# Attention of a fused kernel in bursts of four units, with the mask added to the bias by GpSimd for both query blocks

**Trace summary.** The page is one execution under the profiler, slowest core; times in us unless marked ns, Lnnn a source line. Parts: engine busy times, 40 slices in busy tenths (PEclk is TensorE's granted clock), DMA queues, the critical chain, the costliest instruction groups (busy, mean ns, idle before and its releaser), DMA issues. The chain is left out here.

```text
span 970.4 us, 19878 instructions
## 1 busy us (share of the span) xinstructions
PE 873.9 (90%) x6453; PEld 688.7 (71%) x6454; DVE 651.1 (67%) x2153; ACT 582.9 (60%) x1250; POOL 483.7 (50%) x480
## 2 busy tenths in 40 slices
PE   3769889788579999999999999999999599999996
PEld 2657677667356766666666667666676499999996
DVE  4267999988637777677677776777777445555542
ACT  2046556555137677766777766777667366666662
POOL 1134666666564634555445645446451155555553
PEclk9999999899969999999999999999999799999999
DMA  8500111000074364444545444544431000000000
GB/s 280 177 30 26 45 37 40 32 24 24 1 233 137 127 188 135 153 152 122 170 143 172 141 134 141 177 146 133 151 127 43 1 11 22 22 22 22 22 22 33
DMA packets 89994, 92.65 MB, mean 95 GB/s; under 512 B 7532, under 2 KB 85268, under 8 KB 89780
## 3 DMA queue, kind: packets, MB, share of 16 engines
q1 hardware_dynamic: 87860, 87.36, 28.4%
q10 hardware_dynamic: 1728, 3.15, 1.0%
q0 software_dynamic: 320, 1.05, 0.3%
HBM read 87.32 MB, written 4.23 MB: 94 GB/s over the span
## 5 line engine op out<-in xcount | busy, mean ns | idle before, releaser
L1206 DVE CUSTOM_DVE_ANT_0 b_prob<-ps,b_bias 128x256 f32<-128x256 f32 x512 | 195.4, 419 | 92.0 <-PE ps L999 91.2
L1102 ACT ACTIVATE b_prob<-b_prob,b_lowest 128x256 f32<-128x256 f32 x512 | 226.2, 502 | 3.2 <-DVE b_lowest L1206 3.2
L1294 POOL TENSOR_TENSOR b_bias<-b_bias,b_mask_sum 128x1024 f32<-128x1024 f32 x64 | 150.7, 2383 | 71.5 <-DMA b_bias<-in_fside_Bx16xSxS 42.9
L1010 PE MATMUL ps<-ident,b_prob 128*128 128x128 f32 x1024 | 164.5, 284 | 0.6 <-DVE b_pT L1215 0.5
L1010 PEld LDWEIGHTS ps<-ident,b_prob 128*128 128x128 f32 x1024 | 112.0, 141 | 64.9 <-ACT b_prob L1102 33.4
L1110 ACT ACTIVATE b_pT<-ps 128x512 f32<-128x512 f32 x128 | 76.2, 595 | 85.2 <-PE ps L1010 85.2
L999 PE MATMUL ps<-b_k_apart,b_q 32*128 32x512 f32 x768 | 124.0, 427 | 0.9 <-DVE b_lowest L1206 0.9
L1284 POOL TENSOR_SCALAR b_k_apart<-b_k,b_of_pair 128x512 fp32r<-128x512 f32 x64 | 43.1, 694 | 151.3 <-DVE b_k L1171 151.3
L999 PEld LDWEIGHTS ps<-b_k_apart,b_q 32*128 32x128 f32 x768 | 62.3, 184 | 44.9 <-issue 32.7
L1215 DVE COPY b_pT<-ps 128x512 f32<-128x512 f32 x128 | 86.7, 678 | 1.5 <-PE ps L1010 1.5
L379 PE MATMUL ps<-c_h_part,w_ff 128*128 128x256 f32 x256 | 74.1, 289 | 0.8 <-DVE c_h_part L1447 0.8
(11 more groups left out here) (204 smaller groups left out, 2093.6 us busy)
## 6 DMA issues: line engine op xcount, KB each, us to landing
b_bias<-in_fside_Bx16xSxS SPq DMA_DIRECT2D x64, 1024.0 KB, 5.3
x_lane<-in_x SPq DMA_DIRECT2D x16, 256.0 KB, 2.7
out<-c_rot SPq DMA_DIRECT2D x16, 256.0 KB, 2.1
a_ada<-ada_scratch ACTq DMA_DIRECT2D x12, 256.0 KB, 3.1
b_ff_raw<-in_ff SPq DMA_DIRECT2D x8, 256.0 KB, 5.2
rows<-in_rows SPq DMA_DIRECT2D x1, 1152.0 KB, 12.2
p_w<-in_L_cond_W SPq DMA_DIRECT2D x1, 1024.0 KB, 9.4
w_sr_w<-in_sr_w SPq DMA_DIRECT2D x2, 512.0 KB, 7.9
```

Of the source, the lines that this page charges most:

```text
L1010: last = pe.transpose(ps[:, T_BANK + x % 2, j * P:(j + 1) * P], prob[:, x % NP_, j * P:(j + 1) * P], t["ident"][:, :])
L1102: act.activation(prob[:, r, j * S:(j + 1) * S], prob[:, r, j * S:(j + 1) * S], ACT.Exp, bias=lowest[:, r, j:j + 1], scale=-1.0).then_inc(e ...
L1206: dve.tensor_tensor_reduce(prob[:, r, j * S:(j + 1) * S], ps[:, S_BANK + x % SB, j * S:(j + 1) * S], bias[:, u // GU, 2 * (pair % 2) + j, ...
L1294: pool.tensor_tensor(bias[:, g, :, 1, :], bias[:, g, :, 1, :], mask_sum[l][:, :].rearrange("p (o s) -> p o s", o=1).to_broadcast([P, GH, S ...
```

**Starting point.**

| What | Value |
|---|---|
| Median of three runs | 973.09 us |
| Profiled execution, time | 972.13 us |
| Profiled execution, span | 970.4 us |
| TensorE matmul busy, share of the span | 873.9 us, 90% |
| VectorE busy | 651.1 us, 67% |
| ScalarE busy | 582.9 us, 60% |
| GpSimd busy | 483.7 us, 50% |
| Data moved by DMA | 92.65 MB |

**Task.**

```python
x = _ln(src) * (1.0 + scale) + shift
q = (x @ Wq + bq).reshape(B, S, N_HEAD, HEAD_DIM).transpose(0, 2, 1, 3)
k = (x @ Wk + bk).reshape(B, S, N_HEAD, HEAD_DIM).transpose(0, 2, 1, 3)
v = (x @ Wv + bv).reshape(B, S, N_HEAD, HEAD_DIM).transpose(0, 2, 1, 3)
scores = jnp.einsum('bhqd,bhkd->bhqk', q / math.sqrt(HEAD_DIM), k)
scores = scores + attention_bias
scores = jnp.where(src_mask, -jnp.inf, scores.astype(jnp.float32))
probs = jax.nn.softmax(scores, axis=-1).astype(v.dtype)
ctx = jnp.einsum('bhqk,bhkd->bhqd', probs, v)
ctx = ctx.transpose(0, 2, 1, 3).reshape(B, S, D)
x = x + (ctx @ Wo + bo)
h = _ln(x) * g2 + beta2
ff = _gelu2(h @ W1 + b1) @ W2 + b2
return x + ff
```

**Modification.** A burst is four units: the four head pairs that lie in the four row tiles of 32 rows of TensorE, all for one query block. TensorE makes the scores of a burst together, 12 matmuls in four row tiles, into four banks instead of two units into three banks; it waits until all four units of the burst before are evicted. The mask matmuls of block 0 go away, and GpSimd adds the mask to the bias for both blocks, in two additions of 128 x 1024 a burst. The probabilities are applied burst by burst, with 128 columns a matmul and twice as many matmuls; the context is transposed back burst by burst in the free half of the bank of its values. All projections, and the transposes ahead of them, use one bank. The orders within the slots of all engines are written anew; the bias transfers stay at 1 MB each, now eight heads of one query block. Here is the core of the diff.

```diff
-
     w, vecs, rows = t["w"], t["vecs"], t["rows"]
     UNITS = NH // 2 * TC
-    GH = 4
-    GROUPS = NH // GH
-    GU = UNITS // GROUPS
+    BU = 4
+    BURSTS = UNITS // BU
+    BH = 2 * BU
     VT = 32
-    HALVES = 2
-    SCORES, BIAS, EXPS, TURNS, PARTS = 5, 4, 3, 2, 1
     PAIRS = B // LANES
-    TURN = LANES * UNITS
-    SB = 3
-    S_BANK, T_BANK, V_BANK, X_BANK = 0, 3, 5, 6
+    S_BANK, T_BANK, V_BANK, X_BANK = 0, 4, 6, 7
...
         k_part = sb("b_k", [P, DC, 2, S], F32R)
         k_apart = [sb(f"b_k_apart{l}", [P, DC, 2, 2, S], F32R) for l in range(LANES)]
         v_tile = [sb(f"b_v{l}", [P, TC, NH, VT]) for l in range(LANES)]
-        bias = sb("b_bias", [P, GROUPS, GH, TC, S])
+        bias = sb("b_bias", [P, BURSTS, BH, S])
         mask8 = [sb(f"b_mask8{l}", [P, TC, S], U8) for l in range(LANES)]
-
-        mask = [sb(f"b_mask{l}", [P, S], BF16) for l in range(LANES)]
-        mask_sum = [sb(f"b_mask_sum{l}", [P, S]) for l in range(LANES)]
-        masked = sb("b_masked", [P, P], BF16)
+        mask_sum = [sb(f"b_mask_sum{l}", [P, TC, S]) for l in range(LANES)]
         head_rows = sb("b_head_rows", [P, 8])
         of_pair = sb("b_of_pair", [P, 2])
         NP_ = 4
         prob = sb("b_prob", [P, NP_, 2 * S])
         lowest = sb("b_lowest", [P, NP_, 2])
...
-            def scores(i, x):
-
-                l = x // UNITS % LANES
-                if x % UNITS == 0:
-                    pe.wait_ge(q["mask"], seq(i, x))
-                    pe.wait_ge(q["q_lo"], seq(i, x))
-                if x % 8 == 0:
-                    pe.wait_ge(k_ready, x // 8 + 1)
-                if x + 2 > SB:
-                    pe.wait_ge(scored, 2 * (x + 2 - SB))
-                both = [(heads((x + e) % UNITS), ps[:, S_BANK + (x + e) % SB, :]) for e in range(2)]
-                for (_pair, c), out_ in both:
-                    if c == 0:
-                        pe.matmul(out_, masked[:, :],
-                                  mask[l][:, :].rearrange("p (o s) -> p o s", o=1).to_broadcast([P, 2, S]),
...
+            def scores(y):
+
+                b, m, c = burst_of(y)
+                l = b % LANES
+                if y % BURSTS == 0:
+                    pe.wait_ge(q["q_lo"], b + 1)
+                if c == 0:
+                    pe.wait_ge(k_ready, DC * b + m + 1)
+                if y:
+                    pe.wait_ge(scored, 2 * BU * y)
                 for s, (qh, kh) in enumerate(((0, 0), (0, 1), (1, 0))):
-                    for (pair, c), out_ in both:
-                        row = pair % 4 * 2 * HD
-                        last = pe.matmul(out_, q_part[l][row:row + 2 * HD, qh, pair // 4, c * P:(c + 1) * P],
-                                         k_apart[l][row:row + 2 * HD, pair // 4, kh, :, :].rearrange("p j s -> p (j s)"),
-                                         start=(c != 0 and s == 0), stop=(s == 2))
+                    for e in range(BU):
+                        row = e * 2 * HD
+                        last = pe.matmul(ps[:, S_BANK + e, :], q_part[l][row:row + 2 * HD, qh, m, c * P:(c + 1) * P],
+                                         k_apart[l][row:row + 2 * HD, m, kh, :, :].rearrange("p j s -> p (j s)"),
+                                         start=(s == 0), stop=(s == 2))
                         if s == 2:
                             last.then_inc(score_mm, 1)
...
-            def apply(i, x):
-
-                g, l = x // GU, x // UNITS % LANES
-                pe.wait_ge(q["v_in"], seq(i, x))
-                if g:
-                    pe.wait_ge(half_out, g)
-                for done in copied:
-                    pe.wait_ge(done, (x + 1) // 2)
-                at_ = g % 2 * S
-                for kc in range(TC):
-                    for h in range(GH):
-                        pair = (g * GH + h) // 2
-                        last = pe.matmul(ps[h * VT:(h + 1) * VT, V_BANK, at_:at_ + S],
-                                         v_tile[l][:, kc, g % GROUPS * GH + h, :],
-                                         pT[:, pair % NPT, h % 2 * TC + kc, :, :].rearrange("p c q -> p (c q)"),
-                                         start=(kc == 0), stop=(kc == TC - 1))
+            def apply(y):
+
+                b, m, _c = burst_of(y)
+                if y % BURSTS == 0:
+                    pe.wait_ge(q["v_in"], b + 1)
+                if y:
+                    pe.wait_ge(normed, y)
+                for unit_done in copied:
+                    pe.wait_ge(unit_done, BU // 2 * (y + 1))
+                for g in range(2):
+                    for kc in range(TC):
+                        for h in range(4):
+                            head = 4 * g + h
+                            last = pe.matmul(ps[h * VT:(h + 1) * VT, V_BANK, g * P:(g + 1) * P],
+                                             v_tile[b % LANES][:, kc, m * BH + head, :],
+                                             pT[:, (BU * y + head // 2) % NPT, head % 2 * TC + kc, :],
+                                             start=(kc == 0), stop=(kc == TC - 1))
                 last.then_inc(applied, 1)
 
...
+            def turn_back(y):
+
+                pe.wait_ge(ctx_out, y + 1)
+                for g in range(2):
+                    last = pe.transpose(ps[:, V_BANK, (2 + g) * P:(3 + g) * P], ctxT[:, g * P:(g + 1) * P], t["ident"][:, :])
+                last.then_inc(ctx_back, 1)
 
             for what in (turn_x, queries, keys, values):
-                what(0, 0)
-            pe.wait_ge(once, 2 * LANES + 2)
-            run_slots(pe, slot)
+                what(0)
+            pe.wait_ge(once, ONCE)
+            for k in SLOTS:
+                if k % BU == 0 and in_units(k + BU):
+                    scores(k // BU + 1)
+                y = burst_after(k, BU + 1)
+                if y is not None:
+                    turn_back(y)
+                for when, what, which in ((0, turn_x, proj), (2, queries, proj), (4, keys, proj), (6, turn_ctx, done),
+                                          (8, output, done), (10, values, proj)):
+                    b = which(k, when)
+                    if b is not None:
+                        what(b)
+                if in_units(k + 2):
+                    turn(k + 2)
+                y = burst_after(k, BU - 1)
+                if y is not None:
+                    apply(y)
 
...
-            def add_bias(i, x):
-
-                u = x % UNITS
-                pair, c = heads(u)
+            def add_bias(x):
+
+                y, e = x // BU, x % BU
+                b, m, c = burst_of(y)
                 r = x % NP_
-                dve.wait_ge(score_mm, at(i, x))
-                if u % GU == 0:
-                    dve.wait_ge(bias_in[u // GU], 16 * seq(i, x))
-                if u % GU == 2:
-                    dve.wait_ge(bias_masked, GROUPS * (LANES * i + x // UNITS) + (u // GU + 1))
+                dve.wait_ge(score_mm, x + 1)
+                if e == 0:
+                    dve.wait_ge(bias_in[y % BURSTS], 16 * (b + 1))
+                    dve.wait_ge(bias_masked, y + 1)
                 if x >= NP_:
                     dve.wait_ge(turned, x - NP_ + 1)
                 for j in range(2):
-                    dve.tensor_tensor_reduce(prob[:, r, j * S:(j + 1) * S], ps[:, S_BANK + x % SB, j * S:(j + 1) * S],
-                                             bias[:, u // GU, 2 * (pair % 2) + j, c, :], -1.0, 3.0e38, ALU.add, ALU.min,
+                    dve.tensor_tensor_reduce(prob[:, r, j * S:(j + 1) * S], ps[:, S_BANK + e, j * S:(j + 1) * S],
+                                             bias[:, y % BURSTS, 2 * e + j, :], -1.0, 3.0e38, ALU.add, ALU.min,
                                              lowest[:, r, j:j + 1]).then_inc(scored, 1)
 
...
+            for k in SLOTS:
+                y = burst_after(k, BU + 2)
+                if y is not None:
+                    norm(y)
+                if in_units(k + 4) and k % BU:
+                    add_bias(k + 4)
+                for when, what, which in ((1, x_low, proj), (3, q_low, proj), (5, k_low, proj), (7, ctx_low, done),
+                                          (9, residual, done), (11, v_whole, proj)):
+                    b = which(k, when)
+                    if b is not None:
+                        what(b)
+                if in_units(k + 1) and (k + 1) % 2 == 1:
+                    copy_turned(k + 1)
+                if in_units(k + 4) and k % BU == 0:
+                    add_bias(k + 4)
+                y = burst_after(k, BU + 1)
+                if y is not None:
+                    sums(y)
 
...
-            def mask_bits(i, l):
-                wait_apart(pool, mask_in[l], 16 * i + 16)
-                pool.tensor_copy(mask[l][:, :], mask8[l][:, 0, :])
-                pool.tensor_scalar(mask_sum[l][:, :], mask8[l][:, 1, :], MASKED, 0.0, ALU.mult, ALU.add).then_inc(q["mask"], 1)
-
...
-                for l in range(LANES):
-                    n = LANES * i + (l + 1)
-
-                    if i:
```

(223 more changed lines are left out.)

209 lines of the change are left out of this document (50 added, 159 removed).

**Outcome.** Change in run time: -3.5%.

The changed kernel takes 939.03 us, the median of four runs (936.65 to 941.28), against 973.08 us: a ratio of 0.9646 with a 95% interval of 0.9622 to 0.9671, or 34 us less. The forecast was 933 us, between 903 and 968.

A forecast was written before the change was run, and what follows sets the result against it. The prediction took TensorE, busy 118.69 of 120 us, as the bound: about 3.1 us less work a batch, 50 us over 16 batches, less 10 us for waits, leaves a 40 us gain, so 933 us, range 903 to 968.

The forecast's parts named there:

- 50 us of work: TensorE in the attention: net work saved, 2.3 to 3.9 us a batch, about 3.1, or 50 us over 16 batches.
- Mask matmuls: TensorE, ahead of the scores: four pairs of mask matmuls a batch, 0.53 us each, are removed, saving 2.1 us a batch.
- Scores: TensorE's score matmuls: four row tiles at once cut 5.2 us a batch to 2.6 to 4.2, saving 1.0 to 2.6.
- Applying the probabilities: TensorE: 32 matmul instructions of 128 columns in place of 16 of 256 add 0.8 us a batch.
- The waits: Single evacuation of all four score banks and the one bank of all projections: waits take 10 us off the gain.
- GpSimd: Four more mask additions a batch: 24.5 us, below TensorE's 26.8 us, so close but not bounding alone.
- The strongest way to a slower kernel: GpSimd's additions stretch beside VectorE or wait for keys: 31 us a batch, about 990 us; chance of slower 0.11.

**Why the prediction was right in its sum and wrong in three of its terms.**

**The main cause.** The kernel is 34 us faster because the change takes work off TensorE, which was busy for 237.4 of 240 us in the middle of the attention and had nothing else to give. Two parts of it were put back one at a time in the changed kernel. With the mask matmuls of query block 0 back on TensorE it took 966.2 us, 27 us more. With TensorE held to the scores of two units at a time it took 994.9 us, 56 us more. Together these are 83 us, if they add up; the measured gain is 34 us, so something in the rebuild costs about 49 us. The trace shows what: per batch TensorE's work fell from 29.5 to 23.7 us, 92 us over 16 batches, while its idle time rose from 0.3 to 3.5 us, 52 us over 16 batches. Another 4 us go at the start of the stage, where the first eviction now waits for GpSimd's addition. The forecast of 933 us had the sign, the engine and the range right, and both sizes too small: 50 us of work and 10 us of waits, where the trace shows 92 and 52. That it came within 6 us is luck, as the two errors nearly cancel.

**Mask matmuls, forecast 2.1 us a batch, 34 us in all.** The size of the work was right: four of them hold TensorE for 0.97 us ahead of the scores of a burst, 31 us in all. It is worth 27 us in the bursts and 18 us when the kernel before is given this one change (953.8 us against 972.0). The bursts without it are worth 6 us (966.2 against 972.0), so the two parts of the change bring 10 us more together than one by one.

**Scores, forecast 1.0 to 2.6 us less a batch.** This step failed. The forecast took off a tail of 0.3 us and put six score matmuls at 0.65 us, and twelve at 0.65 to 1.06 us. On TensorE's own timeline the next work stands 0.89 us behind the start of six and 0.90 us behind the start of twelve: twelve was inside its bounds, and six was priced too low. In both kernels the weights of the next matmul, over all 128 rows, stand 0.37 us behind the last score load, and the twelve loads take 0.54 us where six took 0.53. Eight calls of six at 0.9 us became four of twelve at 0.9 us: 3.6 us a batch, 58 us in all. Putting two units at a time back, with a wait between them that makes it somewhat longer than in the kernel before, cost 56. The Trainium skill, "TensorEngine Tiling (Array Packing)", Key Properties, says that changing the tiling mode drains TensorE; the trace agrees with 0.37 us of idle weight loading behind the scores.

**Applying the probabilities, forecast 0.8 us more a batch.** This step failed too: 32 instructions of 128 columns take 1.08 us, 16 of 256 took 1.07 us. The loads took longer (0.81 in place of 0.59 us), but the whole did not; it added nothing.

**The waits, forecast as 10 us.** This is the step that was furthest off: TensorE's idle time rose by 52 us. The forecast named the right kind, waits at the boundary of the bursts and at the one bank of the projections, but took them for small change. In 240 us of the attention VectorE stands 30.0 us before the first scores of a burst, which stand in TensorE's program behind the matmuls that apply the probabilities. With these two swapped the kernel took 945.4 us, 6 us more, as ScalarE's wait for the applied values rose from 15.1 to 42.1 us; with ScalarE's copy behind its exponentials as well, 930.3 us, 9 us less. With the projections after the keys moved one slot, the wait at the one bank vanished, other waits of TensorE took its place and the kernel took 945.7 us, 7 us more. No single hand-over is the loss: the slots tie four engines together, and a wait that is taken away comes back at the next engine. That is argued from where the waits went; which change of order would give back the other 40 us stays open.

**GpSimd, forecast at 24.5 us a batch and not the bound.** Right. It is busy for 24.2 of the 27.3 us of a batch, and with half of its mask additions left out the kernel took 935.9 us, 3 us less, and a batch still took 27.3 us. The strongest way to a slower kernel, additions that stretch beside VectorE, did not come: they took 2,385 ns before and after.

**What one us of TensorE is worth.** In the changed kernel it depends on the place. Read from ten whole batches of each kernel and scaled to 16, mask matmuls ahead of a burst's first scores added 31 us to TensorE's busy time and 31 us to the batches. The scores of two units at a time added 62 and 57 us, and transposes repeated behind the scores 23 and 15 us. TensorE is idle for 13% of this stretch, and more work on it still costs two thirds of its length or more in all three places.

**What to carry to other kernels.**

Price a small matmul group by when the next group of another shape starts, not by its loads or its matmuls: here six and twelve score matmuls both held TensorE for 0.9 us, so that filling the row tiles took off 3.6 us a batch where loads and an assumed tail had suggested 1.0 to 2.6. When an engine at 99% is relieved by a fifth, expect a good part of that as new waits (here 52 of 92 us). Waits in such a ring are not additive: before one is put down as a loss, look whose program would stand next, as a swap that removed 28 us of one engine's waiting in a stretch of 240 us made the kernel 6 us slower.

**What the runs showed of the hardware.**

The order of the row tiles within a burst of 12 did not matter: tile by tile in turn they took 0.97 us, two tiles first and then the other two 0.99 us, with four in progress in the first 0.1 us in both. Only a wait of TensorE on its own scores parted them: 2.02 us, with two in progress in the first 0.1 us. The Trainium skill, "TensorE: Matmul & The Clock Gate", Part 3, The mechanism, has a window of instructions from which loads for another row group are pulled ahead. The trace agrees with that for the loads, twelve in 0.54 and 0.56 us. The same part has the matmuls themselves in strict order of the program; the order with two tiles first does not bear that out, as four of its matmuls were in progress at once where two tiles alone had two.

A change of the number of columns from 256 to 128 with twice as many matmuls in four column tiles cost nothing: 1.07 and 1.08 us.
